# Inverses by one transpose on VectorE, and products with inverses and lower blocks as 32x32 diagonal tiles, in a gated delta-rule decoder layer

## The edit

The substitution works on rows of the inverse in place of columns, so that the inverses leave it in the transposed form that the products take; its operand shapes are the same. `sub_x` gets a second buffer. The DMA round trip over `scr_x` goes, and one transpose on VectorE (`gather_inverses`) writes `xinv`, now 32 columns wide for each part. `a21` is 32 columns wide too and is written by one instruction in place of four. The clearing of `xinv` and `a21` goes. The products with `xinv` and `a21` become four 32x32 tiles on the diagonal of the array in place of one 128x128 block. Their waits are gathered and stand ahead of the last matmul of the projection before them.

```diff
-        xinv = sb("xinv", [P, PARTS, P])
+        xinv = sb("xinv", [P, PARTS, HALF])
-                sp.wait_ge(s_sub, at["sub"])
-                sp.dma_start(scr_x.rearrange("b a g c t -> (b a g) (c t)"),
-                             sub_x[:].rearrange("p c t -> p (c t)")).then_inc(s_xout, 16)
-                sp.wait_ge(s_xout, at["x_out"])
-                sp.wait_ge(s_xfree, at["x_out"])
-                for b in range(QB):
-                    for par in range(2):
-                        sp.dma_start(xinv[b * HALF + par:(b + 1) * HALF:2, :, b * HALF:(b + 1) * HALF],
-                                     scr_x[b, par].rearrange("g c t -> c g t")).then_inc(s_xin, 16)
...
-                    c, r = s // 2 + 1, HALF - 1 - s
-                    a_col = sub_a[:, s:s + 1, s + 1:].broadcast_to([P, c, r])
-                    x_row = sub_x[:, 0:c, s:s + 1].broadcast_to([P, c, r])
+                    c, row = HALF - 1 - k, HALF // 2 - 1 - k // 2
+                    a_row = sub_a[:, c:c + 1, 0:c].broadcast_to([P, k // 2 + 1, c])
+                    x_col = sub_x[n.slot][:, row:, c:c + 1].broadcast_to([P, k // 2 + 1, c])
...
-                nc.vector.transpose(sub_a[:].rearrange("p s t -> p t s"),
-                                    rows.broadcast_to([P, HALF, 2, PARTS])).then_inc(s_at, 1)
+                nc.vector.transpose(sub_a[:], rows.broadcast_to([P, HALF, 2, PARTS])).then_inc(s_at, 1)
+
+            def gather_inverses(n):
+
+                dve.wait_ge(s_sub, n.lin(SUBS, SUBS))
+                if n.at_least(1):
+                    dve.wait_ge(s_xfree, n.lin(1))
+                nc.vector.transpose(xinv[:].rearrange("s g (i a) -> s i a g", a=2), sub_x[n.slot][:]).then_inc(s_xt, 1)
...
-                for b in range(QB):
-                    rows, cols = slice(b * HALF, (b + 1) * HALF), slice(b * HALF, (b + 1) * HALF)
-                    nc.vector.tensor_tensor(
-                        a21[n.slot][rows, :, :, cols],
-                        kq1v[rows, :, 1, HALF:].unsqueeze(1).broadcast_to([HALF, REP, QUADS, HALF]),
-                        dec[rows, :, :, HALF:2 * HALF], ALU.mult).then_inc(s_a21, 1)
+                nc.vector.tensor_tensor(a21[n.slot][:], kq1v[:, :, 1, HALF:].unsqueeze(1).broadcast_to([P, REP, QUADS, HALF]),
+                                        dec[:, :, :, HALF:2 * HALF], ALU.mult).then_inc(s_a21, 1)
...
                 spread_blocks(n)
+                if before is not None:
+                    gather_inverses(before)
                 lower_blocks(n)
...
             final_substitution(Step(NK - 1))
+            gather_inverses(Step(NK - 1))
             thresholds()
...
-            def exact(out, split, col, x_cols):
+            def exact(out, split, col, x_cols, ready=None):
                 terms = [(kc, a, b) for kc in range(KC) for a, b in ((0, x_hi), (0, x_lo), (1, x_hi))]
                 for k, (kc, a, x) in enumerate(terms):
+                    if ready is not None and k == len(terms) - 1:
+                        ready()
...
+            def diagonal(out, blocks, rows_of):
+
+                for q in range(QUADS):
+                    for b in range(QB):
+                        rows = slice(b * HALF, (b + 1) * HALF)
+                        ins = mm(out[rows, q * DH:(q + 1) * DH], blocks(rows, q), rows_of(rows, q),
+                                 start=True, stop=True, tile_position=(b * HALF, b * HALF))
+                return ins
+
             def solve(n, ahead=None):
 
-                pe.wait_ge(s_xin, n.lin(128, 128))
+                def inverses_ready():
+
+                    pe.wait_ge(s_xt, n.lin(1, 1))
+                    if n.at_least(1):
+                        pe.wait_ge(s_opa, n.lin(4, 4))
+                    pe.wait_ge(s_vtc, n.lin(4, 4))
+
+                def first_ready():
+
+                    pe.wait_ge(s_a21, n.lin(1, 1))
+                    pe.wait_ge(s_u1c, n.lin(2, 2))
+
+                def sides_ready():
+
+                    pe.wait_ge(s_r2, n.lin(2, 2))
+
+                if ahead is not None:
+                    project_z(n, (2, 3), ready=inverses_ready)
+                else:
+                    inverses_ready()
                 for r in range(REP):
-                    if n.at_least(1):
-                        pe.wait_ge(s_opa, n.lin(4, 4 + r - 1))
-                    pe.wait_ge(s_vtc, n.lin(4, 3 + r))
-                    for q in range(QUADS):
-                        ins = mm(sv[r][:, q * DH:(q + 1) * DH], xinv[:, r * QUADS + q], vt[:, r, 0, q], start=True, stop=True)
-                    ins.then_inc(s_u1, 1)
+                    diagonal(sv[r], lambda rows, q: xinv[rows, r * QUADS + q],
+                             lambda rows, q: vt[rows, r, 0, q]).then_inc(s_u1, 1)
                 if ahead is not None:
-                    project(ahead, (0,))
+                    project(ahead, (0,), ready=first_ready)
+                else:
+                    first_ready()
```

More of the change, by code:

```diff
@@ L98, in program @@
         a_diag = sb("a_diag", [P, 2, REP, QUADS, HALF])
-        sub_x = sb("sub_x", [P, HALF // 2, HALF])
+        sub_x = [sb(f"sub_x{s}", [P, HALF // 2, HALF]) for s in range(2)]
         sub_t = sb("sub_t", [P, HALF // 2, HALF])
-        xinv = sb("xinv", [P, PARTS, P])
+        xinv = sb("xinv", [P, PARTS, HALF])
         vt = sb("vt", [P, REP, 2, QUADS, DH])
@@ L112, in program @@
         osq = sb("osq", [P, REP, TOK], stack=steps)
-        a21 = [sb(f"a21{s}", [P, REP, QUADS, P], stack=steps) for s in range(2)]
+        a21 = [sb(f"a21{s}", [P, REP, QUADS, HALF], stack=steps) for s in range(2)]
         u1 = sb("u1", [P, REP, QUADS, DH], stack=steps)
@@ L176, in program @@
         inv_rowsv = inv_rows.rearrange("p (g h s) -> p g h s", g=QUADS, h=2)
-        scr_x = nc.dram_tensor("scr_x", (QB, 2, PARTS, HALF // 2, HALF), F32).ap()
         s_const, s_x, s_gin = sem("s_const"), [sem(f"s_x_in{h}") for h in range(2)], sem("s_gin")
@@ L210, in program @@
         s_at = sem("s_at")
-        s_eye = sem("s_eye")
+        s_eye = [sem(f"s_eye{s}") for s in range(2)]
         s_xfree = sem("s_xfree")
         s_sub = sem("s_sub")
-        s_xout, s_xin = sem("s_xout"), sem("s_xin")
+        s_xt = sem("s_xt")
         s_z = sem("s_z")
@@ L282, in _ @@
             sp.dma_start(w_out[0][:], io["w_out"][0]).then_inc(s_wo[0], 16)
-            sp.dma_start(sub_x[:].rearrange("p c t -> p (c t)"), io["eye"]).then_inc(s_eye, 16)
+            for slot in range(2):
+                sp.dma_start(sub_x[slot][:].rearrange("p c t -> p (c t)"), io["eye"]).then_inc(s_eye[slot], 16)
             def counts(n):
@@ L293, in counts @@
                     "step": value(n.lin(1)),
-                    "sub": value(n.lin(SUBS, SUBS)), "x_out": value(n.lin(16, 16)),
                 }
@@ L324, in step @@
                     tail_loads()
-                sp.wait_ge(s_sub, at["sub"])
-                sp.dma_start(scr_x.rearrange("b a g c t -> (b a g) (c t)"),
-                             sub_x[:].rearrange("p c t -> p (c t)")).then_inc(s_xout, 16)
-                sp.wait_ge(s_xout, at["x_out"])
-                sp.wait_ge(s_xfree, at["x_out"])
-                for b in range(QB):
-                    for par in range(2):
-                        sp.dma_start(xinv[b * HALF + par:(b + 1) * HALF:2, :, b * HALF:(b + 1) * HALF],
-                                     scr_x[b, par].rearrange("g c t -> c g t")).then_inc(s_xin, 16)
-                if last >= 1:
-                    sp.dma_start(sub_x[:].rearrange("p c t -> p (c t)"), io["eye"]).then_inc(s_eye, 16)
-                else:
+                if last >= 2:
+                    sp.wait_ge(s_xt, at["next"])
+                    sp.dma_start(sub_x[n.slot][:].rearrange("p c t -> p (c t)"), io["eye"]).then_inc(s_eye[n.slot], 16)
+                if not last:
                     sp.wait_ge(s_zlo, NK)
@@ L357, in _ @@
         def _(pool):
-            nc.gpsimd.memset(xinv[:], 0.0).then_inc(s_xfree, 16)
-            for tile in (a21[0], a21[1]):
-                nc.gpsimd.memset(tile[:], 0.0).then_inc(s_zero, 1)
             nc.gpsimd.memset(sqsum[:], 0.0).then_inc(s_zero, 1)
@@ L368, in substitute @@
             def substitute(n):
-                pool.wait_ge(s_eye, n.lin(16, 16))
+                pool.wait_ge(s_eye[n.slot], n.pair(16, 16))
                 pool.wait_ge(s_at, n.lin(1, 1))
-                for s in range(HAND if n.last() else HALF - 1):
-                    c, r = s // 2 + 1, HALF - 1 - s
-                    a_col = sub_a[:, s:s + 1, s + 1:].broadcast_to([P, c, r])
-                    x_row = sub_x[:, 0:c, s:s + 1].broadcast_to([P, c, r])
[L376 to L380, removed]
+                for k in range(HAND if n.last() else HALF - 1):
+                    c, row = HALF - 1 - k, HALF // 2 - 1 - k // 2
+                    a_row = sub_a[:, c:c + 1, 0:c].broadcast_to([P, k // 2 + 1, c])
+                    x_col = sub_x[n.slot][:, row:, c:c + 1].broadcast_to([P, k // 2 + 1, c])
```

(53 more changed lines are left out.)

## The program it belongs to

```python
def step(state, ts):
    q_t, k_t, v_t, g_t, b_t = ts
    state = state * g_t[..., None, None]
    kv_mem = jnp.einsum('bhk,bhkv->bhv', k_t, state)
    delta = b_t[..., None] * (v_t - kv_mem)
    state = state + jnp.einsum('bhk,bhv->bhkv', k_t, delta)
    o_t = jnp.einsum('bhk,bhkv->bhv', q_t, state)
    return (state, o_t)
_, core = lax.scan(step, state0, (qs, ks_, vs, ge, bs_))
...
core = core * lax.rsqrt(jnp.mean(core * core, axis=-1, keepdims=True) + EPS)
core = core * (1.0 + norm_w)
core = core * jax.nn.silu(z)
return jnp.einsum('bsv,hv->bsh', core, W_out)
```

## Baseline

| | before |
|---|---|
| median of 3 runs | 828.31 us (828.22 to 829.82) |
| the profiled execution: time, span | 826.15 us, 824.4 us |
| TensorE matmuls busy | 725.2 us, 88% |
| VectorE busy | 654.0 us, 79% |
| GpSimd busy | 527.5 us, 64% |
| ScalarE busy | 507.0 us, 62% |
| TensorE busy from 370 to 410 us | 37.37 of 40 us, granted clock 1.00 |
| the transpose L818 | 16 times, starts from 67.7 to 677.4 us |
| packets of the DMA queue | 54258, 39120 of them under 512 B |

### Profiler output for the unedited kernel

How to read it: one execution, slowest core, us unless ns; L and a number is a source line. 1 busy time by engine, 2 the same in 40 slices (tenths; PEclk the granted TensorE clock), 3 DMA queues, 4 the chain that set the end, 5 groups by cost and what they waited for, 6 DMA issues and landing times. The chain is left out here.

```text
span 824.4 us, 16998 instructions
## 1 busy us (share of the span) xinstructions
PE 725.2 (88%) x5330; PEld 586.2 (71%) x5330; DVE 654.0 (79%) x1236; ACT 507.0 (62%) x907; POOL 527.5 (64%) x1030
## 2 busy tenths in 40 slices
PE   5975899898989898989898989898989998772788
PEld 4544478777777777877787777777787877661368
DVE  4959859888888888888888888888888887348783
ACT  3676758484848485848585748575757575122661
POOL 3506768677777777777777786778686853693200
PEclk9999899999999999999999999999999999995979
DMA  3100020211112111202020202020302036100001
GB/s 104 56 0 27 18 74 23 70 28 65 41 49 56 34 42 47 65 25 68 22 56 33 57 33 79 11 65 25 85 5 65 2 86 235 33 0 0 2 0 52
DMA packets 54258, 37.80 MB, mean 46 GB/s; under 512 B 39120, under 2 KB 43472, under 8 KB 53840
## 3 DMA queue, kind: packets, MB, share of 16 engines
q1 hardware_dynamic: 54224, 37.38, 15.7%
HBM read 32.12 MB, written 5.24 MB: 45 GB/s over the span
## 5 line engine op out<-in xcount | busy, mean ns | idle before, releaser
L782 DVE SCALAR_TENSOR_TENSOR arena<-bank,w_tap,arena 128x504 f32<-128x504 f32 (+2 forms) x384 | 255.0, 727 | 28.1 <-ACT arena L497 25.3
L378 POOL TENSOR_TENSOR sub_t<-sub_a,sub_x 128x126 f32<-128x126 f32 (+22 forms) x476 | 176.1, 370 | 119.2 <-DVE sub_a L818 71.5
L380 POOL TENSOR_TENSOR sub_x<-sub_x,sub_t 128x126 f32<-128x126 f32 (+22 forms) x476 | 185.0, 389 | 37.3
L1030 PE MATMUL bank<-x_hi,w_split 128*128 128x512 f32 x512 | 189.9, 419 | 6.1 <-POOL w_split L366 3.8
L1030 PEld LDWEIGHTS bank<-x_hi,w_split 128*128 128x128 f32 x512 | 98.1, 192 | 41.1 <-DVE arena L782 14.3
L1179 PE MATMUL bank<-w_out,core 128*128 128x256 f32 x512 | 122.4, 388 | 3.1 <-DVE core L868 2.2
L497 ACT ACTIVATE arena<-bank,w_tap 128x512 f32<-128x512 f32 x128 | 85.9, 686 | 43.3 <-PE bank L1030 43.3
L1179 PEld LDWEIGHTS bank<-w_out,core 128*128 128x128 f32 x512 | 97.2, 193 | 19.2 <-DVE core L868 2.4
L1030 PE MATMUL bank<-x_lo,w_split 128*128 128x512 f32 x256 | 101.4, 396 | 0.0
L1030 PE MATMUL bank<-x_hi,wz_split 128*128 128x512 f32 x256 | 93.5, 417 | 7.5 <-DVE arena L782 6.8
L396 POOL TENSOR_TENSOR sqsum<-sqsum,osq 128x1024 f32<-128x1024 f32 x32 | 77.3, 2417 | 20.7 <-DVE sub_x L756 17.7
(11 more groups left out here) (153 smaller groups left out, 1424.1 us busy)
## 6 DMA issues: line engine op xcount, KB each, us to landing
w_raw<-in_w_qkv SPq DMA_DIRECT2D x16, 512.0 KB, 4.5
w_out<-in_w_out SPq DMA_DIRECT2D x16, 257.0 KB, 3.9
wz_raw<-in_w_z SPq DMA_DIRECT2D x16, 256.0 KB, 3.2
sub_x<-in_eye SPq DMA_DIRECT2D x16, 256.0 KB, 3.0
scr_x<-sub_x SPq DMA_DIRECT2D x16, 256.0 KB, 2.0
xinv<-scr_x SPq DMA_DIRECT2D x128, 32.0 KB, 2.2
arena<-in_w SPq DMA_DIRECT2D x2, 1024.0 KB, 5.0
attn<-in_x SPq DMA_DIRECT2D x2, 512.0 KB, 3.9
```

The source lines that it names most:

```text
L378: nc.gpsimd.tensor_tensor(sub_t[:, 0:c, 0:r], a_col, x_row, ALU.mult).then_inc(s_sub, 1)
L380: nc.gpsimd.tensor_tensor(sub_x[:, 0:c, s + 1:], sub_x[:, 0:c, s + 1:], sub_t[:, 0:c, 0:r], ALU.subtract).then_inc(s_sub, 1)
L782: ins = nc.vector.scalar_tensor_tensor(out, pre, w_tap[n.slot][:, blk * TAPS + tap:blk * TAPS + tap + 1], out, ALU.mult, ALU.add)
L1030: ins = mm(out, split[:, a, col(kc)], x[:, kc, x_cols], start=(k == 0), stop=(k == len(terms) - 1))
```

## Forecast, written ahead of the run

TensorE was taken to carry the period of about 40 us; the first product starting 0.5 to 0.7 us later in 14 periods adds 7 to 10 us, less 1 us at the end: 835.5 us, range 825 to 848.

## Timing with the edit

The kernel now needs 4.4% more time.

| | before | after |
|---|---|---|
| median | 828.26 us (826.10 to 829.82, 4 runs) | 863.43 us (863.20 to 867.08, 4 runs) |
| ratio, 95% interval | | 1.0437 (1.040 to 1.0473) |
| span of the profiled execution | 824.4 us | 861.4 us |
| TensorE matmul records | 5330 | 7634 |
| mean granted clock, 98 to 640 us | 0.99 | 0.97 |

A forecast was written before the change was run, and what follows sets the result against it.

The forecast's parts named there:

- the shorter VectorE chain: VectorE ahead of the additions: one 512-column transpose replaces four multiplications of 1.73 us, one multiplication stays; additions some 0.2 us earlier.
- the wait for both additions: TensorE ahead of the first product with the inverses: waits for both attn additions, not just the first, 0.65 us more.
- the held-back matmul: TensorE, first product: one projection matmul, about 0.23 us, still has to run after the wait for the additions.
- One wait a period, ended by the additions on VectorE; the DMA round trip is not on the path.: Mid-kernel: TensorE idles once per period, 2.49 us, until the first attn addition; the DMA of the inverses landed long before.
- The additions start 0.2 us earlier.: VectorE: the new transpose takes about 1.0 us, one multiplication about 0.4, so the attn additions start some 0.2 us earlier.
- VectorE becomes so much faster that the wait shrinks: Rival: faster transposes and single multiplication shrink TensorE's wait, and 4 us at the end arrive: 823 us; faster had 0.24.
- The wait for the second addition costs 0.65 us, the held-back matmul 0.23 us.: TensorE, each of 14 periods: waiting for both additions adds 0.65 us, one projection matmul behind the wait about 0.23 us.
- The products keep their time.: TensorE's products with the inverses: four diagonal tiles run side by side, 64 records in about 2 us, no added time.
- At the end little arrives, 1 us off.: Kernel end: last solve loses its 4.09 us wait, but square sums follow GpSimd's quantization until 727.38 us; 1 us gained.

The follow-up runs named there:

- run 5330: Not a run label: the number of TensorE matmul records in the kernel before the change, 5330, against 7634 after it; measured times 828.26 and 863.43 us.

## Review

### Why the prediction was wrong

The direction was right, slower, but 863.43 us lie outside the range of 825 to 848 us around 835.5 us. The forecast loss was 7 us, the measured one 35.2 us.

**The main cause is the tiles,** which the forecast had put at no cost. With one whole 128x128 block in place of each four tiles and all else as changed, the kernel took 828.66 us, 34.8 us less than 863.43 us (its products are then not those of the layer). That kernel holds everything the forecast did price, the shorter VectorE chain, the wait for both additions and the held-back matmul, and it is no slower than before by any clear margin (ratio 1.0016, 0.9993 to 1.0039). The forecast had 7 to 10 us for these parts. So "slower" came true almost wholly by what the sum did not hold, and that is luck.

**Where the 35 us are.** All but 1.6 us of the longer span (37.0 us) lie in the 14 periods ahead of the last solve (period: from one step's first product with the inverses to the next's, 40.5 us before). There are three parts.

- TensorE's loop, 15.1 us. TensorE ran 7634 matmul records where it had run 5330. From 210 to 600 us no instruction block was fetched before, 40 after, and none again with whole blocks in place of the tiles, so with tiles the body of its loop no longer stays with the engine. At each of five turns of the loop one block is fetched, TensorE stops some 2.6 us (13.2 us in all) and then runs for a while at a granted clock of 0.50, so that those periods take 45.1 to 47.0 us, ordinary ones at full clock 41.4 us. With TensorE's loop written out and nothing else changed, the kernel took 848.38 us, 15.1 us less, and the stop was gone although 33 blocks were still fetched in that stretch. The same edit before the change was worth nothing (827.62 against 827.84 us). The Trainium skill, "Runtime: NRT & Kernel Launch", section "Instruction fetch mechanics", says that an engine fetches its instructions ahead in blocks of 16 KiB and that a taken branch to a place it no longer holds forces a fetch before it can go on. The trace agrees: blocks of 16384 bytes in mid-loop, and a stop of 2.6 us at the turn alone. That page puts what is held at two such blocks, and here the trace shows more. A pass of the loop before the change is about 4.8 blocks (an estimate from the 23 blocks that the same kernel, written out, fetched in 390 us), and none was fetched at its turns; after the change a pass is about 7.0 blocks. How much TensorE holds was not measured, only that the body before stays and the body after does not.
- The gathered waits, 22.4 us beside the tiles. With the loop written out, putting the waits of the three products back to one for each head, ahead of the product, brought 848.38 down to 826.01 us. 13.6 of these 22.4 us are 0.97 us in each of 14 periods; most of the rest lies in periods in which the clock fell (mean granted clock 0.97, and 0.99 with the waits put back). With whole blocks the same waits cost only 9.2 us (828.66 against 819.43 us), so 13 of the 22.4 us belong to waits and tiles together. With the wait for both additions kept, but behind the projection's last matmul, the kernel took 841.81 us.
- The tiles' own time, 6.6 us (826.01 against 819.43 us), 0.5 us a period: with waits put back the period was 40.43 us with tiles and 39.9 to 40.0 us with whole blocks.

Against these stands a gain of about 0.55 us a period on VectorE, so that with whole blocks and waits put back the kernel took 819.43 us, 1% less than before (again not the layer's products). The step from the kernel before to that one, -8.8 us, and the three parts, 6.6, 22.4 and 15.1 us, add up to the 35.2 us, up to rounding. The parts are prices in this order of edits; the tiles with the waits put back and TensorE's loop kept were not run.

**Point by point.**

- "One wait a period, ended by the additions on VectorE; the DMA round trip is not on the path." Right. With TensorE's loop written out and the waits of the products in their old places, no DMA round trip being left, the first product still starts 0.1 us after the first addition has ended (at 394.02 us, the addition of 0.68 us having begun at 393.24 us).
- "The additions start 0.2 us earlier." Right in kind, the size is off. From the start of the spreading transpose to the additions 3.75 us became 3.16 to 3.19 us. The new transpose took 1.0 us and the single multiplication 0.4 us, as estimated, but each starts before the one ahead has ended, so durations must not be added; starts must be subtracted. The rival "VectorE becomes so much faster that the wait shrinks" had this part of its mechanism right.
- "The wait for the second addition costs 0.65 us, the held-back matmul 0.23 us." Nearly right: 0.6 and 0.39 us.
- "The products keep their time." This step failed in part. 64 records of tiles did take 1.95 us, as worked out from the column tiles, so they do overlap fully. But the term took the product alone. The way from the first product to the output products grew from 8.29 us (395.75 to 404.04) to 8.81 us (359.16 to 367.97 in the changed kernel with its loop written out), 0.52 us, at its switches from whole blocks to tiles and back; with whole blocks and the waits put back it is 8.30 us. The Trainium skill, "TensorEngine Tiling (Array Packing)", section "Key Properties", says that changing the tiling mode drains TensorE. The trace agrees: the six matmuls of a projection that stood between two products took 1.46 us from first start to the next product's first start, and now take 1.59 us.
- The sum of these sizes is 0.39 + 0.6 + 0.52 - 0.59 = 0.9 us a period, and 41.4 - 40.5 = 0.9 us was measured in ordinary periods. That makes 13 us; the forecast had 7 to 10. Without the tiles' 0.52 us the forecast's own terms come to 0.4 us a period, 6 us, as the gain on VectorE was three times what it took; with whole blocks and gathered waits the period grew by only 0.25 us (40.75 against 40.5 us).
- What the sum had no term for is the instruction stream: the count of TensorE's instructions was in the diff (32 matmuls for 8 in every product), and the loop's turn, 15 us, is the largest single part that the forecast left out. The second is the clock. The forecast had no term for its falls. Before the change four of 14 periods had a fall to 0.50 and took 41.95 us against 40.5 us. After it the clock fell eleven times in the same 14 periods, each time within 1.5 us of the end of one of TensorE's stops, five of them at the loop's turns.
- "At the end little arrives, 1 us off." That little arrives is right, but the end became longer, not shorter: from the first product of the solve before the last to the end of the span 142.5 us became 145.0 us. The last solve lost its wait of 4.1 us and ran its first product in 1.95 us against 3.55 us, but the square sums still waited for GpSimd's quantization, and TensorE, idle for 4.07 us there, then ran their 16 records in 3.57 us (1.95 us before), at a granted clock of 0.50.

Why the clock falls more often with tiles and gathered waits together, and how its falls divide among the parts, is not settled. They move from kernel to kernel, and the parts given in us a period are those at full clock.

### What to carry to other kernels

Where a change multiplies the instructions of an engine that runs a loop, count them, and look in the DMA view for instruction blocks inside the loop: if there are none before and some after, every turn may stop the engine. Here writing the loop out removed the stop. Do not gather the waits of two halves of a job at the place where the engine is already waiting: the first half can start on the first signal, and work held back behind the wait is paid in full. When one engine's chain is forecast, subtract start times of the trace, since durations of neighbours overlap, and count a switch of tiling as a cost of its own (here 0.52 us for six switches). And measure the parts of a change against each other: the gathered waits cost 9 us beside whole blocks and 22 us beside tiles.

### What the runs showed of the hardware

- In this trace the five stops by instruction fetch, 13.2 us, are put down to the gating on VectorE. With the loop written out TensorE ran on 0.8 us before the last gatings began (371.69 against 372.52 us), and the queue of kind "instruction" fetches one block at each of the stops.
- A loop body of about 4.8 blocks of 16384 bytes was not fetched anew from 210 to 600 us; one of about 7.0 blocks was, at about 9 blocks a pass (estimates from the blocks fetched in 390 us).
- Fetching instruction blocks in straight-line code cost nothing that shows: before the change 23 blocks in place of none in 390 us went with 827.62 against 827.84 us, and after it 33 blocks with ordinary periods of 41.4 us, as in the loop between its turns.
- Four 32x32 tiles on the diagonal run side by side for 32-bit data: 64 records in 1.95 us, against 16 whole records in 1.95 to 2.02 us.
- A transpose of 1024 columns took 2.07 to 2.09 us written in order, and 2.11 us written spread (median of its 16 runs 2.12 against 2.07 us).
